# Key-value rows and values change engines in the packed steps of a gated attention and expert kernel

### What is the reference?

```python
# third part: for each head and batch, 512 query rows, 512 key-value rows, 128 columns a head
q = rmsnorm((layernorm(x) @ Wq)_head, gq)
k = rmsnorm((ctx @ Wk)_head, gk)
v = (ctx @ Wv)_head
x = x + tanh(g_xattn[1]) * sum_over_heads(softmax(q @ k.T / sqrt(128)) @ v @ Wo_head)
# fourth part: rows sorted by expert, inner width 352
h = silu(rows @ gate[e].T) * (rows @ up[e].T)
x = x + tanh(g_ffn[1]) * sum_over_topk(weight * (h @ down[e].T))
```

### What was edited?

In packed steps the copy of the second key-value rows goes from ScalarE to VectorE, and the rounding of the values from VectorE to ScalarE. On ScalarE the rounding of the fresh `wo` and `wq` goes ahead of `values_hi`, and the tanh of the gate's first half ahead of `probs_hi(0)`. On VectorE `inner(0)`, which waits for that tanh, goes ahead of `probs_lo(0)`, and the first addition follows the copy. The one semaphore of both copies becomes two (`kv_first`, `kv_second`). Steps that aren't packed keep their order; `take` did nothing in packed steps.

```diff
@@ -521,7 +521,7 @@
                         return
                     need(pe, p_lo, 4, w, 4)
                     need(pe, v_lo, 1, w, 1)
-                    need(pe, kv_copied, 2, min(u, NI - 1), 2)
+                    need(pe, kv_second, 1, min(u, NI - 1), 1)
                     for j in range(NT):
                         last = product(j_bank[0][:], [a[:, w % 2, 1, j * P:(j + 1) * P] for a in kv],
                                        [a[:, j, :] for a in probT], j == 0, j == NT - 1)
@@ -548,7 +548,7 @@
                         need(pe, q_lo, 1, u, 1)
                         need(pe, q_squared, 2, u, 2)
                     else:
-                        need(pe, kv_copied, 2, u, 2)
+                        need(pe, kv_second, 1, u, 1)
                         if value:
                             need(pe, o_lo, 1, w, 1)
                     for a in range(2):
@@ -564,7 +564,7 @@
                         return
                     if 0 in tiles:
                         pe.wait_ge(wq_lo, SET[t] + 1)
-                        need(pe, kv_copied, 2, t, 1)
+                        need(pe, kv_first, 1, t, 1)
                     for dj in tiles:
                         last = product(j_bank[1][:], [a[:, dj * HD:(dj + 1) * HD] for a in wq],
                                        [a[:, ITEMS[t][1], dj, :] for a in xnT], dj == 0, dj == DT - 1)
@@ -833,20 +833,35 @@
                     need(act, w_mm, 4, w - 1, 4)
                     copy_hi(oT[0][:], j_bank[0][:]).then_inc(o_hi, 1)
 
-                def key_value_rows(half):
+                def first_rows():
                     if not proj:
                         return
-                    need(act, kv_mm, 2, t, half + 1)
-                    if half == 0:
-                        need(act, kT_mm, 1, u, 1)
-                        need(act, v_lo, 1, u, 1)
-                    nc.scalar.copy(kv_raw[:, 2 * half:2 * half + 2, :],
-                                   j_bank[1 - half][:].rearrange("p (a c) -> p a c", a=2)).then_inc(kv_copied, 1)
+                    need(act, kv_mm, 2, t, 1)
+                    need(act, kT_mm, 1, u, 1)
+                    need(act, v_lo, 1, u, 1)
+                    nc.scalar.copy(kv_raw[:, 0:2, :],
+                                   j_bank[1][:].rearrange("p (a c) -> p a c", a=2)).then_inc(kv_first, 1)
+
+                def second_rows():
+                    if not proj:
+                        return
+                    need(act, kv_mm, 2, t, 2)
+                    nc.scalar.copy(kv_raw[:, 2:4, :],
+                                   j_bank[0][:].rearrange("p (a c) -> p a c", a=2)).then_inc(kv_second, 1)
+
+                def values_rows():
+                    if not proj:
+                        return
+                    need(act, kv_second, 1, t, 1)
+                    need(act, pv_mm, 1, w, 1)
+                    copy_hi(kv[0][:, t % 2, 1, :].rearrange("p (j c) -> p j c", j=NT),
+                            kv_raw[:, :, HD:2 * HD]).then_inc(v_hi, 1)
 
                 def key_squares():
                     if not proj:
                         return
-                    need(act, kv_copied, 2, t, 2)
+                    need(act, kv_first, 1, t, 1)
+                    need(act, kv_second, 1, t, 1)
                     need(act, k_scaled, 1, u, 1)
                     for i in range(NT):
                         nc.scalar.activation(ksq[:, i, :], kv_raw[:, i, 0:HD], ACT.Square, scale=HD ** -0.5,
@@ -926,26 +941,32 @@
                 gate_up_hi(0)
                 rows_to_hi()
                 if packed:
+                    if fresh(w):
+                        split_wo(w)
+                    if fresh(t):
+                        split_wq(t)
                     values_hi()
-                softmax(0)
-                if not packed:
-                    values_hi()
-                softmax(1)
-                if fresh(w):
-                    split_wo(w)
-                if t and fresh(t):
-                    split_wq(t)
-                key_value_rows(0)
-                probs_hi(0)
-                if packed:
+                    softmax(0)
+                    softmax(1)
+                    first_rows()
+                    gate_tanh(0)
+                    probs_hi(0)
                     gate_up_hi(1)
                     softmax(2)
-                    gate_tanh(0)
-                    key_value_rows(1)
                     key_squares()
+                    values_rows()
                     softmax(3)
                 else:
-                    key_value_rows(1)
+                    softmax(0)
+                    values_hi()
+                    softmax(1)
+                    if fresh(w):
+                        split_wo(w)
+                    if t and fresh(t):
+                        split_wq(t)
+                    first_rows()
+                    probs_hi(0)
+                    second_rows()
                     key_squares()
                     softmax(2)
                     softmax(3)
@@ -1237,10 +1258,20 @@
                 def values_rows():
                     if not proj:
                         return
-                    need(dve, kv_copied, 2, t, 2)
+                    need(dve, kv_first, 1, t, 1)
+                    need(dve, kv_second, 1, t, 1)
                     need(dve, pv_mm, 1, w, 1)
                     nc.vector.tensor_copy(kv[0][:, t % 2, 1, :].rearrange("p (j c) -> p j c", j=NT),
                                           kv_raw[:, :, HD:2 * HD]).then_inc(v_hi, 1)
+
+                def second_rows():
+                    if not proj:
+                        return
+                    need(dve, kv_mm, 2, t, 2)
+                    need(dve, kT_mm, 1, u, 1)
+                    need(dve, v_lo, 1, u, 1)
+                    nc.vector.tensor_copy(kv_raw[:, 2:4, :],
+                                          j_bank[0][:].rearrange("p (a c) -> p a c", a=2)).then_inc(kv_second, 1)
 
                 def add_of(w, i):
                     if w < 0:
@@ -1364,20 +1395,16 @@
                     values_lo()
                 if deferred(t - 1):
                     add_before(3)
-                probs_lo(0)
-                maximum(2)
-                shift(2)
-                take(2)
-                inner(0)
-                values_rows()
-                if t == 0:
-                    slots()
-                add(0)
-                maximum(3)
-                shift(3)
-                take(3)
-                probs_lo(1)
                 if packed:
+                    inner(0)
+                    probs_lo(0)
+                    maximum(2)
+                    shift(2)
+                    second_rows()
+                    add(0)
+                    maximum(3)
+                    shift(3)
+                    probs_lo(1)
                     add(1)
                     probs_lo(2)
                     inner(1)
@@ -1388,6 +1415,18 @@
                     add(3)
                     probs_lo(3)
                 else:
+                    probs_lo(0)
+                    maximum(2)
+                    shift(2)
+                    take(2)
+                    values_rows()
+                    if t == 0:
+                        slots()
+                    add(0)
+                    maximum(3)
+                    shift(3)
+                    take(3)
+                    probs_lo(1)
                     probs_lo(2)
                     query_lo()
                     add(1)
```

More of the change, by code:

```diff
@@ L253, in flamingo_kernel @@
             sem("wq_hi"), sem("wq_lo"), sem("wkv_hi"), sem("wkv_lo"), sem("wo_hi"), sem("wo_lo"))
-        kv_mm, kv_copied, k_squares, k_scaled, v_hi, v_lo = (
-            sem("kv_mm"), sem("kv_copied"), sem("k_squares"), sem("k_scaled"), sem("v_hi"), sem("v_lo"))
+        kv_mm, kv_first, kv_second, k_squares, k_scaled, v_hi, v_lo = (
+            sem("kv_mm"), sem("kv_first"), sem("kv_second"), sem("k_squares"), sem("k_scaled"), sem("v_hi"), sem("v_lo"))
         kT_mm, kT_hi, kT_lo = sem("kT_mm"), sem("kT_hi"), sem("kT_lo")
```

### What does the profiler show before the change?

One profiled execution on the slowest core, in us unless ns is written; L12 is line 12 of the kernel. 1 busy time (PEld: TensorE's weight loads), 2 busy tenths in 40 slices (PEclk: granted clock), 3 DMA queues, 4 the chain that ended last, 5 costly groups with the idle time before them and its releaser, 6 DMA issues.

```text
span 1571.5 us, 23995 instructions
## 1 busy us (share of the span) xinstructions
PE 1469.1 (93%) x8122; PEld 1238.3 (79%) x8122; DVE 1134.2 (72%) x2125; ACT 989.1 (63%) x2238; POOL 842.1 (54%) x662
## 2 busy tenths in 40 slices
PE   5888879999999999999999999999999998999997
PEld 4777768888887778888888888888788887778885
DVE  7776567777777777767677776767777676688776
ACT  6864446667666666666666666576666665566653
POOL 3444245555554465656656666575756564664431
PEclk9999989999999999999999999999999999999999
DMA  6310001111111334343333424333343431331002
GB/s 235 124 45 14 1 20 55 41 48 45 51 41 55 105 108 136 98 134 118 125 120 119 142 95 138 120 115 123 125 130 106 127 128 34 94 88 34 8 1 81
DMA packets 53367, 138.56 MB, mean 88 GB/s; under 512 B 5312, under 2 KB 5312, under 8 KB 53248
## 3 DMA queue, kind: packets, MB, share of 16 engines
q1 hardware_dynamic: 49488, 124.71, 24.2%
q0 software_dynamic: 3760, 12.32, 2.8%
HBM read 122.60 MB, written 14.42 MB: 87 GB/s over the span
## 4 chain that ended last, share of the span: by engine, by line
PE 55%; DVE 22%; ACT 11%; issue 7%; POOL 4%; DMA 1%; ACTq 0%; POOLq 0%; DVEq 0%; SPq 0%
PE w_bank L436 7%; PE j_bank L436 6%; PE j_bank L438 6%; PE j_bank L437 6%; PE w_bank L438 6%; PE w_bank L437 6%; PE t_bank L515 4%; ACT prob L818 3%; DVE probT_lo L982 3%; DVE kv_hi L1242 3%; DVE neg_max L1192 3%; ACT probT_hi L720 3%; PE s_bank L436 2%; PE s_bank L438 2%; PE s_bank L437 2%
## 5 line engine op out<-in xcount | busy, mean ns | idle before, releaser
L982 DVE TENSOR_TENSOR probT_lo<-t_bank,probT_hi 128x512 fp32r<-128x512 f32 x264 | 179.4, 690 | 264.8 <-ACT probT_hi L720 262.9
L818 ACT ACTIVATE prob<-s_bank,neg_bias,q_scale 128x512 f32<-128x512 f32 x256 | 198.7, 777 | 267.8 <-DVE neg_bias L1213 267.8
L1252 DVE SCALAR_TENSOR_TENSOR x_sb<-w_bank,inv_sum,x_sb 128x512 f32<-128x512 f32 x256 | 189.9, 743 | 1.0 <-PE w_bank L438 1.0
L1192 DVE TENSOR_REDUCE neg_max<-s_bank 128x1 f32<-128x512 f32 x256 | 168.7, 680 | 0.0
L515 PE MATMUL t_bank<-ident,prob 128*128 128x128 f32 x1024 | 155.1, 274 | 7.5 <-ACT prob L818 5.4
L720 ACT CAST probT_hi<-t_bank 128x512 fp32r<-128x512 f32 x264 | 152.7, 592 | 4.4 <-PE t_bank L515 4.2
L436 PE MATMUL w_bank<-wo_lo,oT_hi 128*128 128x512 f32 x256 | 118.6, 463 | 38.8 <-DVE x_sb L1252 32.7
L1480 POOL TENSOR_TENSOR q_scale<-q_ss,minus_half 128x4 f32<-128x4 f32 x64 | 65.9, 1029 | 158.6 <-DVE q_ss L1205 158.6
L436 PE MATMUL j_bank<-wkv_lo,cT_hi 128*128 128x256 f32 x512 | 145.1, 283 | 4.7 <-DVE oT_lo L982 2.7
L515 PEld LDWEIGHTS t_bank<-ident,prob 128*128 128x128 f32 x1024 | 123.6, 141 | 28.8 <-ACT prob L818 6.9
L1409 POOL TENSOR_TENSOR sqs_lo<-xn,sqs_hi 128x512 fp32r<-128x512 f32 x64 | 83.4, 1304 | 115.8 <-ACT xn L876 115.8
(11 more groups left out here) (242 smaller groups left out, 4547.1 us busy)
## 6 DMA issues: line engine op xcount, KB each, us to landing
stage<-w SPq DMA_DIRECT2D x96, 256.0 KB, 2.8
xnT_raw<-w_gu SPq DMA_DIRECT2D x31, 704.0 KB, 4.1
cT_raw<-w_gu SPq DMA_DIRECT2D x31, 704.0 KB, 4.5
xnT_raw<-w_dn SPq DMA_DIRECT2D x16, 768.0 KB, 4.4
cT_raw<-w_dn SPq DMA_DIRECT2D x15, 768.0 KB, 4.7
planes<-bits SPq DMA_DIRECT2D x16, 512.0 KB, 3.9
y<-stage SPq DMA_DIRECT2D x31, 256.0 KB, 4.2
x_sb<-x SPq DMA_DIRECT2D x5, 1024.0 KB, 10.3
```

Source lines behind the costliest of these rows:

```text
L818: nc.scalar.activation(prob[:, i, :], s_bank[i % 2][:], ACT.Exp, bias=neg_bias[:, u % 2, i:i + 1], scale=q_scale[:, u % 2, i:i + 1], accum ...
L982: return nc.vector.tensor_tensor(dst, src, hi, ALU.subtract)
L1192: nc.vector.tensor_reduce(neg_max[:, u % 2, i:i + 1], s_bank[i % 2][:], AX_X, ALU.max, negate=True).then_inc(own_max, 1)
L1252: nc.vector.scalar_tensor_tensor(out=here, in0=w_bank[0 if packed else i % 2][:], scalar=inv_sum[:, w % 2, i:i + 1], in1=here, op0=ALU.mul ...
```

### How fast was the old version?

| what | value |
|---|---|
| median time (3 runs, 1573.67 to 1574.45) | 1574.27 us |
| time of the profiled execution | 1573.27 us |
| its span | 1571.5 us |
| PE (TensorE matmul) busy | 1469.1 us, 93% |
| DVE (VectorE) busy | 1134.2 us, 72% |
| ACT (ScalarE) busy | 989.1 us, 63% |
| POOL (GpSimd) busy | 842.1 us, 54% |
| chain that ended last | PE 55%, DVE 22%, ACT 11%, issue 7%, POOL 4% |
| length of a packed step, from one `inner(0)` to the next | 24.85 us (902.18 to 927.03) |

### What did the forecast say?

It took TensorE as the bound in packed steps, with one regular hole ahead of the output projection's second tile. 32.7 us of waits and 3 us of slow restarts made 36 us saved: 1538 us, range 1530 to 1553.

### What happened to the run time?

Faster: a run takes 3.0% less time than it did.

| | median | runs |
|---|---|---|
| before, beside the change | 1573.97 us | 1573.13 to 1574.45 |
| with the change | 1526.05 us | 1525.2 to 1526.95 |

The ratio is 0.9696, 95% interval 0.9679 to 0.9713: 47.9 us or 3% faster. The profiled span fell from 1571.5 to 1523.4 us. The clock granted to TensorE was 0.988 of full speed before and 0.987 after, so it has no part in this.

What follows compares the result with a forecast made beforehand.

Steps and rivals of the forecast that it cites:

- The hole closes: Ahead of the output projection's second tile: the first addition comes 2.0 us earlier, more than TensorE's 1.20 us wait.
- 32.7 us of waits: Whole kernel: TensorE's idle time ahead of the output projection's second tile, waiting for VectorE's first addition, all saved.
- 3 us of slow restarts: First matmul after the hole takes 0.50 us, the next 0.40 us: about 0.10 us saved in each of 31 steps.
- The rest of the step is dense matmul: TensorE in packed steps outside that hole: no other regular hole, so the gain isn't given back.
- The addition comes 2.0 us earlier: VectorE's first addition: 1.15 us tanh wait and 1.52 us rounding go, a 0.68 us copy comes.
- the gate operations would fill waiting time: VectorE: with the tanh earlier, the two gate operations fill time in which it waits for ScalarE anyway.
- ScalarE's rounding fits into its 1.94 us of idling: ScalarE loses a copy, gains a rounding of like size, which fits its 1.94 us idle before the last softmax tile.
- The earlier rounding of fresh weights uses idle time and brings little by itself: ScalarE: rounding fresh `wo` and `wq` earlier uses idle time and brings little by itself; no size given.
- GpSimd's subtraction might become the next wait: Its end at 904.05 lies 1.0 us before the second tile's old start; part of the gain may be lost there.
- The way to a slower kernel: ScalarE's tanh and rounding delay probabilities 0.3 us or more; TensorE waits 0.4 us longer in 31 steps: 1587 us; slower: 0.03.

### Why was the prediction right in its direction and too small?

Before the change, TensorE's one large stop in each packed step was ahead of the second tile of the output projection, until VectorE's first addition freed the bank. The main cause of the gain of 47.9 us is that this addition no longer stands behind an operation that waits for GpSimd, and no longer behind the wait for the gate's tanh: it follows the start of the first subtraction for the low part of the probabilities by 2.11 us instead of 4.75 us (medians), and the mean hole of 1.22 us is gone. Less waiting for additions ahead of the third and fourth tiles added 0.4 us a step, and a new wait took 0.2 us back. Neither half does it: with the exchange of engines alone the kernel took 1552.91 us, with the tanh and gate operations moved alone 1577.89 us, beside 1573.75 us before; with both, and the fresh weights rounded at the old place, 1526.99 us.

- **The hole closes: right.** Between 620 and 1400 us TensorE's matmuls waited 29.1 us in all for the addition before, and not at all after; its weight loads waited 50.1 us before and 1.7 us after. The addition ends 1.56 us (median) before TensorE wants the bank.
- **The size, 32.7 us of waits and 3 us of slow restarts, 36 us: too small, and this is the step that failed.** A term was mis-sized, and others were put at nothing.
  - The 32.7 us are the profile's idle time, which counts from the modelled end of the matmul before. That end lies 0.39 us after its start, while an unhindered successor starts 0.23 us after it. In the step that I read the idle time was 1.20 us, but the second tile started at 905.04 and the matmul before it at 903.45: the loss was 905.04 - 903.45 - 0.23 = 1.36 us. From start to start the hole and the restart behind it cost 1.22 + 0.10 = 1.32 us a step, where I had 1.05 + 0.10: 5 us in 31 steps. The Trainium skill, page "TensorE: Matmul & The Clock Gate", section "Step-by-step: what each phase is for", says that the drain of one matmul overlaps the fill of the next; 0.23 us between starts beside a recorded 0.39 us agree with it, as far as a modelled end can.
  - The prediction's "The rest of the step is dense matmul" was wrong. The third and fourth tiles also waited for additions: a hole of 0.27 us ahead of the fourth stood in the waits of the weight load (`PEld`), not of the matmul. From start to start these tiles gave back 0.12 and 0.30 us a step; a new wait of the next scores for the lower half of the queries took 0.21 us. Net 0.2 us a step, 6 us. Together with the 5 us this is the gap between 36 and 48 us, nearly whole.
- **The addition comes 2.0 us earlier, 1.15 us by the tanh's wait and 1.52 - 0.68 us by the copy in place of the rounding: mis-sized and wrongly put together.** It moved by 2.6 us against the first probability subtraction. The prediction said that the gate operations would fill waiting time, but the sum left out that their own 0.7 us also leave the path. And the two delays don't add in the way the sum took: the 1.52 us were mostly a wait for GpSimd's subtraction, ending 0.28 to 0.29 us after it in all 31 steps. With the tanh and gate operations moved alone, the 1.15 us saved were only waited longer, and the kernel lost 4 us.
- **ScalarE's rounding fits into its 1.94 us of idling: right.** With the rounding back on VectorE, behind the first addition, the time was 1526.29 us, beside 1526.05 us, so on ScalarE it costs nothing that shows.
- **The earlier rounding of fresh weights uses idle time and brings little by itself: right beside the rest of the change,** 1526.99 us without it against 1526.05 us. By itself it was not tried, and before the change the hole was 1.02 us in most steps without fresh weights and 1.22 us or more in those with them.
- **GpSimd's subtraction might become the next wait: it did not.** TensorE's wait for the scaled keys is 0.8 us, once, between 620 and 1400 us. The scaled keys came late with the exchange alone, but not for the subtraction: VectorE's copy stood behind its wait for the tanh, ScalarE squared the keys late, GpSimd idled 0.89 us for them after its subtraction had ended, and 0.23 us a step were lost.
- **The way to a slower kernel** was that the tanh and the rounding delay ScalarE's chain and TensorE waits 0.4 us longer in each step. With the tanh and gate operations alone moved there was such a delay: the hole grew by 0.13 us, 4 us in all. In the full change the 1.56 us of slack hide it.

### What carries over to other kernels?

Before adding up what a move saves on an engine, ask of each duration whether it is work or a wait in disguise: an operation that takes 0.42 us in one place and 1.52 us in another has a partner, and its end will be fixed to that partner's. Two waits ahead of the same instruction may have to be removed together; tried one by one, one of them may look worthless or harmful. And measure holes of TensorE from start to start, matmuls and weight loads both, since the idle time that the profile gives starts only at a modelled end.

### What did the runs show of the hardware that was not expected?

The fp32 rounding from SBUF to SBUF on VectorE (128x512) takes 0.42 us, and up to 1.79 us when it starts inside a GpSimd subtraction; in 93 cases in three traces its end came 0.28 to 0.29 us after GpSimd's. A copy of the same size from a bank, 0.68 us in the one step without a subtraction, took 0.68 to 0.69 us beside the same subtractions, and the subtraction itself took 3.23 us beside the rounding and 3.24 us beside the copy (medians). So the copy that is slower by itself is the faster one here, by 0.7 to 0.8 us.
